# Token rows, split gate and up weights, and a second load queue in the paged experts of a two-layer decoder

## The diff under test

In the page stage (`expert_pages`): gate and up are computed from a split of the weights and of the transposed rows into a high and a low part (type float32r) as three matmuls each, high by high, high by low, low by high. Down takes the hidden activations as the stationary operand, 128 tokens at a time, so its result has tokens as rows; the transposes back and one copy are dropped, and ScalarE copies the result. The transposes of rows have two banks. The expert weights are asked for by the sync engine, into five buffers. VectorE makes the low part of the rows, ScalarE the high parts, GpSimd the low part of the weights.

In the sort stage (`expert_sort`): the bias of down, left out of the pages, is added by a matmul of the combine weights, which VectorE spreads to 16 columns (`weigh`), TensorE turns and ScalarE copies. The layer statistics of a later group stand earlier on VectorE, GpSimd's `scales` one token tile later, the key and value pieces at other places of the orders, and some loops over k are one instruction. Second keys count on other semaphores. The diff is cut to its core.

```diff
@@ -1741,7 +1742,7 @@
         return held.enter_context(nc.sbuf_tensor("s_" + name, shape, dt))
 
     RING = 3
-    ROUTE, PLACE = 9, 3
+    ROUTE, PLACE = 9, 5
     tables, tri_ready, values_set, padded = (sem(n) for n in ("tables", "tri_ready", "values_set", "padded"))
     x_loaded, scattered, stored = ([sem(f"{n}{i}") for i in range(k)] for n, k in
                                    (("x_loaded", RING), ("scattered", RING), ("stored", 2)))
@@ -1749,10 +1750,12 @@
     xT_done, xT_ready, logits_done = sem("xT_done"), sem("xT_ready"), sem("logits_done")
     route, route_exp, marks_ready, ranks_done = sem("route"), sem("route_exp"), sem("marks_ready"), sem("ranks_done")
     place, pos_ready = sem("place"), sem("pos_ready")
+    comb_ready, comb_turned, comb_copied = sem("comb_ready"), sem("comb_turned"), sem("comb_copied")
     gate_done, up_done, act_done, hidden, down_done = (sem(n) for n in ("gate_done", "up_done", "act_done", "hidden", "down_done"))
     yT_ready, y_back, added = sem("yT_ready"), sem("y_back"), sem("added")
     shared = dict(gate_done=gate_done, up_done=up_done, act_done=act_done, hidden=hidden, down_done=down_done,
-                  yT_ready=yT_ready, y_back=y_back, y_ready=added, xT_done=xT_done, xT_ready=xT_ready)
...
@@ -1811,18 +1816,16 @@
                                  mem.parts[:].rearrange("p u t k d -> p (u t k d)")[:, 0:FN]).then_inc(padded, 16)
             return
         for g in range(FG):
-            if g:
-                keys["sync"](sp, "store_values", 2 * g - 1)
             keys["sync"](sp, "load", 2 * g + 2)
             if g:
                 keys["sync"](sp, "store_keys", 2 * g - 1)
             keys["sync"](sp, "store_values", 2 * g)
             keys["sync"](sp, "load", 2 * g + 3)
-            keys["sync"](sp, "store_keys", 2 * g)
             store(g)
             if g + RING < FG:
                 load(g + RING)
-        keys["sync"](sp, "store_values", AG - 1)
+            keys["sync"](sp, "store_values", 2 * g + 1)
+            keys["sync"](sp, "store_keys", 2 * g)
         keys["sync"](sp, "store_keys", AG - 1)
 
     def tensor(pe, at=None):
...
@@ -1866,12 +1869,22 @@
                 pe.wait_ge(hidden, 2 * g + b)
             nc.tensor.matmul(up_ps, wsh[:, b, 1, :], xT[g % 2][:], start=True, stop=True).then_inc(up_done, 1)
 
+        def turn_weights(g):
+            pe.wait_ge(comb_ready, g + 1)
+            if g:
+                pe.wait_ge(added, g)
+            for t in range(FT):
+                last = nc.tensor.transpose(tail[0:NE, t * P:(t + 1) * P], comb[:, t, :], mem.ident[:])
+            last.then_inc(comb_turned, 1)
+
         def down(g):
+            pe.wait_ge(comb_copied, g + 1)
             if g:
                 pe.wait_ge(yT_ready, g)
+            nc.tensor.matmul(y0[:, :], bdown[:], combT, start=True, stop=False)
             for b in range(2):
                 pe.wait_ge(hidden, 2 * g + b + 1)
-                last = nc.tensor.matmul(y0[:, :], wsh[:, b, 2, :], hid[:, b], start=b == 0, stop=b == 1)
+                last = nc.tensor.matmul(y0[:, :], wsh[:, b, 2, :], hid[:, b], start=False, stop=b == 1)
             last.then_inc(down_done, 1)
 
         def back_y(g):
...
@@ -1899,9 +1912,9 @@
                 transpose_x(g + 1)
             gate(g, 0)
             if g:
-                keys["tensor"](pe, "values", was)
                 keys["tensor"](pe, "project", was)
             up(g, 0)
+            turn_weights(g)
             gate(g, 1)
             keys["tensor"](pe, "turn", now)
             if g:
@@ -1914,13 +1927,13 @@
                 keys["tensor"](pe, "stack1", was)
             down(g)
             keys["tensor"](pe, "project", now)
+            keys["tensor"](pe, "turn", now + 1)
+            keys["tensor"](pe, "stack0", now)
             if more:
                 rank(g + 1)
-            keys["tensor"](pe, "turn", now + 1)
-            keys["tensor"](pe, "stack0", now)
+            keys["tensor"](pe, "values", now + 1)
             back_y(g)
             keys["tensor"](pe, "stack1", now)
-        keys["tensor"](pe, "values", AG - 1)
         keys["tensor"](pe, "project", AG - 1)
         keys["tensor"](pe, "stack0", AG - 1)
...
@@ -1943,6 +1956,12 @@
             act.wait_ge(route, ROUTE * h + 2)
             nc.scalar.activation(pexp[:, :, 0:ne], z[:, :, 0:ne], ACT.Exp).then_inc(route_exp, 1)
 
+        def copy_weights(g):
+            act.wait_ge(comb_turned, g + 1)
+            if g:
+                act.wait_ge(down_done, g)
+            nc.scalar.copy(combT, tail[0:NE, :]).then_inc(comb_copied, 1)
+
         def copy_y(g):
             act.wait_ge(down_done, g + 1)
             if g:
...
@@ -2054,6 +2075,18 @@
             nc.vector.tensor_tensor(mem.weight[:, h], top[:, :, 0:KTOP], rows(wsum[:].unsqueeze(2), KTOP), ALU.mult)\
                 .then_inc(route, 1)
 
+        def weigh(h):
+            dve.wait_ge(route, ROUTE * h + 9)
+            flat = mem.weight[:, h].rearrange("p t k -> p (t k)")
+            nc.vector.tensor_tensor(spots[:].rearrange("p t k e -> p (t k) e"), onehot[:].rearrange("p t k e -> p (t k) e"),
+                                    flat.unsqueeze(2).to_broadcast([P, FT * KTOP, NE]), ALU.mult).then_inc(place, 1)
+            dve.wait_ge(place, PLACE * h + 4)
+            if h:
+                dve.wait_ge(comb_turned, h)
+            nc.vector.tensor_tensor(comb[:], spots[:, :, 0, :], spots[:, :, 1, :], ALU.add).then_inc(place, 1)
+            dve.wait_ge(place, PLACE * h + 5)
+            nc.vector.tensor_tensor(comb[:], comb[:], spots[:, :, 2, :], ALU.add).then_inc(comb_ready, 1)
+
         def place_rows(h):
             here = rank_ps[:, 0:FT * NE].rearrange("p (t e) -> p t e", t=FT)
             dve.wait_ge(ranks_done, h + 1)
@@ -2063,15 +2096,15 @@
             nc.vector.tensor_tensor(mem.base[:, (h + 1) % 2, :], rank_ps[:, FT * NE:], mem.base[:, h % 2, :], ALU.add)\
                 .then_inc(place, 1)
             dve.wait_ge(place, PLACE * h + 1)
-            for k in range(KTOP):
-                last = nc.vector.tensor_tensor(spots[:, :, k, :], onehot[:, :, k, :], ranks[:], ALU.mult)
-            last.then_inc(place, 1)
+            nc.vector.tensor_tensor(spots[:], onehot[:], ranks[:].unsqueeze(2).to_broadcast([P, FT, KTOP, NE]), ALU.mult)\
+                .then_inc(place, 1)
             dve.wait_ge(place, PLACE * h + 2)
             nc.vector.tensor_reduce(mem.pos[:, h], spots[:], AX.X, ALU.add).then_inc(place, 1)
             dve.wait_ge(place, PLACE * h + 3)
             if h >= RING:
                 dve.wait_ge(scattered[h % RING], 16 * FT * KTOP * (h // RING))
             nc.vector.tensor_copy(posu[:, h % RING, :], mem.pos[:, h].rearrange("p t k -> p (t k)")).then_inc(pos_ready, 1)
+            weigh(h)
 
         def multiply(g, b):
             dve.wait_ge(up_done, 2 * g + b + 1)
...
@@ -2115,13 +2148,11 @@
         for g in range(FG):
             more = g + 1 < FG
             now, was = 2 * g, 2 * g - 1
-            if g:
-                keys["vector"](dve, "place", was)
             multiply(g, 0)
+            if g + 2 < FG:
+                statistics(g + 2)
             if g:
                 keys["vector"](dve, "low", was)
-            if g + 2 < FG:
-                statistics(g + 2)
             multiply(g, 1)
             if more:
                 route_scores(g + 1)
@@ -2129,13 +2160,13 @@
             if more:
                 route_top(g + 1)
                 route_marks(g + 1)
+            keys["vector"](dve, "low", now)
             if g + 2 < FG:
                 normalise(g + 2)
             if more:
                 place_rows(g + 1)
-            keys["vector"](dve, "low", now)
             add_residual(g)
-        keys["vector"](dve, "place", AG - 1)
+            keys["vector"](dve, "place", now + 1)
         keys["vector"](dve, "low", AG - 1)
 
     def gpsimd(pool, at=None):
@@ -2153,7 +2184,7 @@
             pool.wait_ge(pos_ready, g + 1)
             pool.wait_ge(xn_ready, g + 1)
             for t in range(FT):
-                if t == 1 and g + 2 < FG:
+                if t == 2 and g + 2 < FG:
                     scales(g + 2)
                 for k in range(KTOP):
                     col = t * KTOP + k
...
+    w = [mem.stage[:, i * WROW:(i + 1) * WROW] for i in range(WRING)]
     y = sb("y", [P, 2, FT, D])
-    xT = [mem.xcT, mem.o_sb]
+    xh = [mem.qk[:, 0, :], mem.kstage[:, 0:2, :].rearrange("p j t -> p (j t)")]
+    xl = [mem.qk[:, 1, :], mem.kstage[:, 2:4, :].rearrange("p j t -> p (j t)")]
+    high, low = (m[:, 0:2 * RING, :].rearrange("p (r i) f -> p r i f", i=2) for m in mem.wu)
     activated = mem.probs[:, 0, :].rearrange("p (n t) -> p n t", n=2)
     hid = mem.probs[:, 1, :].rearrange("p (n t) -> p n t", n=2)
-    yT = mem.probsT
     ne = EXPERTS[0]
     thr, below, pidx = sb("thr", [P, FG + 1]), sb("below", [P, ne, ne]), sb("pidx", [P, 1])
```

(188 more changed lines are left out.)

45 lines of the change are left out of this document (24 added, 21 removed).

## The program it belongs to

```python
logits = xt @ gate_w.T
scores = softmax(logits)
topk_w, topk_idx = top_k(scores, 3)
topk_w = topk_w / (sum(topk_w) + 1e-20)
comb = zeros((T, 15)).at[arange(T)[:, None], topk_idx].add(topk_w)
h = einsum('td,efd->etf', xt, fc1_w) + fc1_b[:, None, :]
xh, g = h[..., :128], h[..., 128:]
a = gelu(g, approximate=False) * xh * geglu_mult[:, None, :]
yexp = einsum('etf,edf->etd', a, fc2_w) + fc2_b[:, None, :]
y = einsum('etd,te->td', yexp, comb)
hs = xt @ s_fc1_w.T + s_fc1_b
as_ = gelu(hs[..., 256:], approximate=False) * hs[..., :256] * s_geglu_mult
ys = as_ @ s_fc2_w.T + s_fc2_b
x2 = x1 + (y + ys)            # x2 feeds the second layer
```

## Where the time went without the edit

| what | value |
|---|---|
| time, median of 3 runs | 1801.21 us (1799.66 to 1803.11) |
| the profiled execution: its own time, its span | 1806.66 us, 1805.0 us |
| sort stage, 430 to 468.5 us of the span (two groups): busy us of PE, DVE, ACT, POOL | 31.22, 23.69, 18.66, 25.64 |
| granted TensorE clock there | 0.85 |
| page stage, 724 to 940 us: busy us of PE, DVE, ACT, POOL | 208.26, 102.98, 111.15, 70.80 |
| granted TensorE clock there | 0.99 |
| DMA share and rate in the page stage | 0.70, 206 GB/s |
| 800 to 900 us: DMA share of the hardware queue (15.29 MB), of the software queue (5.76 MB, the expert weights) | 47.6%, 24.2% |

### Its profile

One profiled execution on the slowest core, in us unless ns is written; L12 is line 12 of the kernel. 1 busy time (PEld: TensorE's weight loads), 2 busy tenths in 40 slices (PEclk: granted clock), 3 DMA queues, 4 the chain that ended last, 5 costly groups with the idle time before them and its releaser, 6 DMA issues. The chain is left out here.

```text
span 1805.0 us, 42898 instructions
## 1 busy us (share of the span) xinstructions
PE 1584.3 (88%) x13077; PEld 1229.1 (68%) x13077; DVE 1282.4 (71%) x3581; ACT 1059.8 (59%) x1937; POOL 944.5 (52%) x1075
## 2 busy tenths in 40 slices
PE   7999999977877875999972888888879999999998
PEld 6888888855545553555532777777757777777776
DVE  3999999975665662555433888888767778786875
ACT  3777777744544542555532777677655666656564
POOL 4444444436666673333327777777135656555554
PEclk9999999998888886999985999999989999999999
DMA  2433344445555654667762666676620101010100
GB/s 79 101 94 93 93 103 101 117 151 181 200 191 174 207 195 169 198 208 212 209 176 67 180 190 198 183 199 188 175 68 19 28 26 35 17 35 17 35 12 24
DMA packets 187059, 223.31 MB, mean 124 GB/s; under 512 B 22432, under 2 KB 138784, under 8 KB 186816
## 3 DMA queue, kind: packets, MB, share of 16 engines
q1 hardware_dynamic: 170688, 184.39, 34.0%
q0 software_dynamic: 16256, 37.51, 7.8%
HBM read 117.75 MB, written 87.29 MB: 114 GB/s over the span
## 5 line engine op out<-in xcount | busy, mean ns | idle before, releaser
L1597 POOL TENSOR_TENSOR ff_hl<-probs,ff_hh 128x512 fp32r<-128x512 f32 x128 | 166.5, 1301 | 198.3 <-ACT ff_hh L1301 198.3
L926 POOL DMA_INDIRECT parts<-paged,slot_now x192 | 186.0, 969 | 74.8 <-issue 53.3
L2160 POOL DMA_INDIRECT sorted<-s_xn,s_posu x192 | 185.2, 965 | 64.5 <-issue 56.8
L623 ACT ACTIVATE probs<-probs 128x1024 f32<-128x1024 f32 x128 | 137.3, 1073 | 107.0 <-DVE probs L784 99.8
L463 PE MATMUL bank<-qk,wd 128*128 128x256 f32 x768 | 144.0, 311 | 40.8 <-DVE qk L746 30.4
L489 PE MATMUL bank<-kst,qst 128*128 128x256 f32 x1024 | 164.5, 304 | 8.4 <-DVE probs L784 5.1
L1295 ACT ACTIVATE probs<-bank 128x512 f32<-128x512 f32 x176 | 105.1, 597 | 89.9 <-PE bank L1167 86.2
L489 PEld LDWEIGHTS bank<-kst,qst 128*128 128x128 f32 x1024 | 140.2, 194 | 17.6 <-issue 10.0
L463 PEld LDWEIGHTS bank<-qk,wd 128*128 128x128 f32 x768 | 106.3, 195 | 63.8 <-issue 37.5
L502 PE MATMUL bank<-ident,probs 128*128 128x128 f32 x1024 | 137.0, 277 | 13.2 <-ACT probs L623 12.1
L630 ACT COPY probsT<-bank 128x512 f32<-128x512 f32 x256 | 138.6, 598 | 10.1 <-PE bank L502 5.5
(11 more groups left out here) (277 smaller groups left out, 4473.6 us busy)
## 6 DMA issues: line engine op xcount, KB each, us to landing
kst<-kstage SPq DMA_DIRECT2D x128, 128.0 KB
vals<-vst SPq DMA_DIRECT2D x32, 512.0 KB, 3.8
keys<-kstage SPq DMA_DIRECT2D x32, 512.0 KB
kst<-keys SPq DMA_DIRECT2D x128, 128.0 KB
vst<-vals SPq DMA_DIRECT2D x32, 512.0 KB
p_x<-sorted SPq DMA_DIRECT2D x62, 256.0 KB, 2.7
paged<-p_y SPq DMA_DIRECT2D x62, 256.0 KB, 3.6
p_w<-in_wpage POOLq DMA_DIRECT2D x62, 194.0 KB, 3.6
```

What stands on the lines that cost most here:

```text
L623: nc.scalar.activation(mem.probs[:, t, :], mem.probs[:, t, :], ACT.Exp).then_inc(exp_done, 1)
L926: nc.gpsimd.indirect_dma_start(out=mem.parts[:, h.u, t, k, :], out_offset=None, in_=dram["paged"], in_offset=bass.IndirectOffsetOnAxis(ap= ...
L1597: nc.gpsimd.tensor_tensor(hl[b % LAG], hid[:, n], hh[b % LAG].bitcast(F32), ALU.subtract).then_inc(h_lo, 1)
L2160: nc.gpsimd.indirect_dma_start(out=dram["sorted"], in_=xn[:, g % RING, t, :], in_offset=None, out_offset=bass.IndirectOffsetOnAxis(ap=posu ...
```

## On the chip

The edit saved 0.67% of the run time.

The kernel after takes 1789.64 us (median of ten executions, 1778.55 to 1796.91), the kernel before 1801.59 us (median of ten, 1799.66 to 1804.92). The ratio is 0.9933, 95% interval 0.9914 to 0.9952: faster by 0.7%, where 1764 us was forecast, in a range of 1742 to 1786 us. The ten executions after are spread over 18 us, those before over 5 us.

A forecast was written before the change was run, and what follows sets the result against it. TensorE was taken to bound the page stage, busy 208.26 of 216 us. From 1801 us: minus 40 for pages, minus 3 at their end, plus 3 for the sort stage, plus 3 before the first gate, gives 1764 us, range 1742 to 1786 us.

The forecast's parts named there:

- The sort stage was to end 3 us longer: Sort stage: about 24 us of added TensorE work at granted clock 0.85, set against waits the new order attacks; ends 3 us longer.
- The return: Sort stage, per group: the new order attacks GpSimd's 2.9 us wait for statistics and TensorE's 2.5 us wait for keys' low part.
- the danger: Sort stage: statistics now stand ahead of one low part and may make it wait for the load of x; no size given.
- A page was to take 2.80 us, a gain of 40 us: Page stage: TensorE's work per page falls from 3.45 to 2.72 us, 2.80 us with waiting; 62 pages gain 0.65 us each.
- The other engines stayed below: Page stage, per page: ScalarE about 2.3 us, VectorE about 2.1 us, GpSimd about 1.3 us, all below TensorE's time.
- with some waiting: Page stage: the allowance that takes a page from TensorE's sum of 2.72 us to 2.80 us.
- The weights leave the software queue, and so the transfers were to keep up: Page stage: the software queue held 24.2% of DMA time for little data; with weights off it, transfers should keep up.
- The start and end of the page stage: Page stage: 3 us more before the first gate for the split, about 3 us less at the end without transposes back.
- The strongest way to the other side: Both stages: sort takes 24 us plus 1.5 us per group of waits, pages stay 3.4 us; 1843 us; slower given 0.05.

## Looking back

### Why the prediction missed

**The main cause.** The kernel took 1789.64 us where 1764 us was forecast and 1801.59 us was the time before. The page stage gave 28 us and the sort stage took 18 us back. It did so because two parts of the change met in one loop from group to group: VectorE's residual, the store behind it, the load of x for three groups later into the freed buffer, the statistics of that x, the keys' low part behind the statistics on VectorE, TensorE's stacking behind the low part, and by TensorE's fixed order the residual again. The change put the 0.8 us in which VectorE spreads the combine weights ahead of the residual, inside this loop. With that spreading moved behind the residual, and all work kept, the kernel took 1756.48 us in place of 1789.64 us; with the low part put ahead of the statistics instead, 1754.49 us. Without the bias work at all, and the new order kept, it took 1752.25 us. The loop in the timeline after:

```profile
595.86 0.35 DVE L2081 TENSOR_TENSOR s_spots<-s_onehot,weight 128x192 f32<-128x192 f32 x1
...
596.25 0.24 DVE L2086 TENSOR_TENSOR s_comb<-s_spots 128x64 f32<-128x64 f32 x1
...
596.52 0.23 DVE L2088 TENSOR_TENSOR s_comb<-s_comb,s_spots 128x64 f32<-128x64 f32 x1
...
596.66 0.68 DVE L2121 TENSOR_TENSOR s_xnew<-bank,s_x 128x512 f32<-128x512 f32 x1
...
597.87 0.45 SPq L1792 DMA_DIRECT2D s_x<-x  x1
...
601.20 0.87 DVE L2012 BATCH_NORM_STATS2 s_st<-s_x 128x6 f32<-128x128 f32 x4 [0.95 <-DMA s_x<-x]
...
602.65 0.47 DVE L1716 SCALAR_TENSOR_TENSOR qk<-bank,bqk,qk 128x256 fp32r<-128x256 f32 x1
...
603.27 0.71 PE L1688 MATMUL bank<-qk,wd 128*128 128x256 f32 x4 [2.40 <-DVE qk L1716]
```

The three instructions from 595.86 us are the spreading. The residual follows, then the load of x is issued; VectorE waits 0.95 us for it to land, makes statistics, and only then the low part, for which TensorE has waited 2.40 us. Of the 26 us by which the forecast missed, about 15 us are in the sort stage (18.2 us for 3 us) and about 12 us in the page stage (28.1 us for 40 us). That the kernel became faster at all, as forecast, it owes to the page stage alone.

**How 0.8 us became some 30 us.** The medians differ by 33.2 us, the two profiled spans by 1783.7 - 1754.7 = 29.0 us. By their 13 middle groups, a group takes 20.75 us after and 18.67 us with the spreading moved: 2.08 us, or 27 us over the 13; the outer groups are alike. About 0.6 us of it stands in the groups at full clock (18.0 to 18.2 us against 17.3 to 17.8 us), 8 us in all. The rest, some 19 us, goes with the clock: 5.3 us of a group at the 1.2 GHz level against 2.4 us, at half a microsecond of time for each. That split rests on one execution of each kernel, and the long stretches are uneven: with the spreading moved, one group still took 26.48 us at a granted clock of 0.68. From 410 to 650 us, first after, then with the spreading moved (granted clock third from the end):

```profile
410.00:650.00 240.00, 194.94 (x1083) 124.11 (x1084) 140.64 (x643) 106.99 (x182) 149.91 (x155) 0.86 0.50 180
```

```profile
410.00:650.00 240.00, 199.09 (x1226) 129.59 (x1227) 157.83 (x711) 120.03 (x206) 165.03 (x170) 0.94 0.57 199
```

The Trainium skill, "TensorE: Matmul & The Clock Gate", section "What's actually happening", says that the halved clock is the default state and that activity of TensorE releases it. These two rows agree in direction: the kernel in which TensorE waits longer in each group has the lower clock. That the waits of the loop bring the clock down is an inference from these runs; the clock was not set by itself in any of them, and the run with the low part ahead of the statistics reached the shorter time at a mean clock of 0.89.

**The sort stage was to end 3 us longer: this is the step that failed most.** It was a sum of two prices, 24 us for the bias work less about 21 us that the new order would return. The return was near what it gives without the bias work: the new order, with its merged loops, then gave 19.2 us (1771.42 to 1752.25 us). The price of the bias work was not: in the old order, with the merged loops, it added 4.6 us (1771.42 to 1776.06 us), and in the new order 37.4 us (1752.25 to 1789.64 us). So the new order made the kernel with the bias work not faster but 13.6 us slower (1789.64 against 1776.06 us; 10 us by the ratios). The prediction named the danger, that the statistics stand ahead of a low part and may make it wait for the load of x, and gave it no price. With the low part put ahead of the statistics TensorE's wait for it fell from 42.7 to 13.0 us in 240 us, and the kernel by 35.2 us: that is the price. GpSimd's wait for the statistics, part of the return, did go (37.7 us from 410 to 650 us before, 0.4 us after), but GpSimd then waited 50.7 us there for offsets. The sum also left out that the spreading on VectorE lies on the way to that load. TensorE's bias work was priced at its full length (1.3 us per group, more at the lower clock); with the spreading out of the loop the whole path costs 4.2 us (1756.48 against 1752.25 us, with intervals that overlap). That it mostly fills time in which TensorE waited anyway is argued, not measured.

**A page was to take 2.80 us, a gain of 40 us: right about TensorE's work, wrong in size.** TensorE's part was near: 2.72 us forecast, 2.77 us from down to down in an undisturbed page. Down took 0.88 us for 0.90 us (six more weight loads in the records, eight against two, where seven were counted), the transposes 0.40 us for 0.43 us, gate and up 1.49 us for 1.39 us. The other engines stayed below, as said: from 760 to 900 us VectorE was busy for 1.70 us per page (2.1 us forecast), ScalarE for 1.94 us (2.3 us), GpSimd for 1.29 us (1.3 us). The pages came at 2.98 us, and with the sort stage of before the kernel gained 28.1 us and not 40 us. The term that was mis-sized is "with some waiting": 0.08 us in the sum, 0.2 to 0.3 us in the traces. The page before was taken at 3.45 us from one cycle, where all 62 pages averaged 3.57 us; against the 3.07 us after, that is 0.50 us per page where 0.65 us was forecast.

**The weights leave the software queue, and so the transfers were to keep up: wrong.** The software queue did not take its time for little data: it moved 5.76 of 21.05 MB, 27%, in a third of the two queues' time (24.2% of 71.8%). And the change does not add a load queue, as the title has it, but leaves one for rows, weights and stores. DMA of the kernel before, 800 to 900 us, in which 29 pages were stored, and after, 760 to 900 us, 47 pages:

```profile
q1 hardware_dynamic: 8390, 15.29, 47.6%
q0 software_dynamic: 1856, 5.76, 24.2%
...
p_w<-in_wpage POOLq DMA_DIRECT2D x29, 194.0 KB, 3.6
```

```profile
q1 hardware_dynamic: 20200, 33.81, 82.6%
...
paged<-p_y SPq DMA_DIRECT2D x47, 256.0 KB, 3.8
p_x<-sorted SPq DMA_DIRECT2D x46, 256.0 KB, 3.5
stage<-in_wpage SPq DMA_DIRECT2D x47, 194.0 KB, 4.0
```

Before, the two queues took 71.8% of 100 us, 2.48 us of the 16 engines per page. After, the one queue takes 82.6% of 140 us, 2.46 us per page. The move changed who asks, not what the transfers cost, and with shorter pages the same cost is a larger share. The Trainium skill, "Trainium Kernel Development and Optimization", section "Key Constraints", says the same: transfers asked for by the sync, scalar and GpSimd engines run on the same 16 DMA engines, and asking from several only saves issue time. The trace agrees, 2.48 against 2.46 us. With 37% of a page's bytes left out, and the old sort stage, the page fell to 2.86 us from 3.04 us. Four result buffers instead of two left the pages at 3.00 us. So the load on the transfers is likely part of what holds the pages above 2.77 us, and the rest is open.

**The start and end of the page stage** were forecast at 3 us each way and cancel. From the table to the first copied result are 14.8 us after and 16.2 us before, so the split of weights and rows did not lengthen the start; the term was not needed. What the end gave was not measured apart.

**The strongest way to the other side**, pages held at 3.4 us by hand-overs, and a sort stage 48 us longer, came in neither half: pages took 2.98 us, and the new sort stage cost 18.2 us over the old one.

### What to carry to other kernels

In a stage where every engine has a fixed order and buffers are refilled from group to group, follow the loop through the refill: what stands ahead of the instruction that frees a buffer, and what stands behind the first use of the load, can set the period of all engines, however little of it there is (0.8 us here). Price two changes of one stage together, since each alone was cheap or good here (the bias path added 4.6 us in the old order, the new order gave 19.2 us without the path), and the new order with the path was 13.6 us slower than the old order with it. When an engine's work per item shrinks, divide the DMA time per item by the new period before the gain is booked: with 2.46 us of DMA time for each 2.77 us of TensorE's work the pages here came at 2.98 us.

### What the runs showed of the hardware that was not expected

- Groups of equal work in one execution fall into lengths that go with the granted TensorE clock: 18.19 us at 1.00, 22.64 us at 0.77. Whether this makes the executions spread is open: those after are spread over 18 us, but those with the old order and the bias path over 9 us (1770.38 to 1779.73 us) though its groups all lie between 19.3 and 20.0 us, and those with the low part ahead of the statistics over 5 us with groups from 16.4 to 20.9 us.
- A float32 matmul of 512 columns split into four of 128 with other stationary operands costs hardly more: 0.88 us for the eight records of down after, 0.86 us for the two records of one matmul of 512 columns before. The six more weight loads were hidden.
- A page's transfers cost the DMA engines the same whether the weights go by the software queue or with the rest by the hardware queue: 2.48 us per page against 2.46 us.
